# Fill matmuls on TensorE between the last norms of an eight-core decoder, and after its first load

### What does this kernel compute?

```python
def reference(x, ctx, ...):
    x = _layernorm(x + _L0_attn_ref(x, ...))         # 6 layers: softmax of q and k, k^T v, q (k^T v), w_out
    x = _layernorm(x + _L0_xattn_ref(ctx, x, ...))   # masked self-attention, cross-attention, FFN; post-norms
    x = _layernorm(x + _L0_ffn_ref(x, ...))          # relu(x w1 + b1) w2 + b2, residual, norm
    return x
```

### What was edited?

TensorE's program alone is changed. Four fills come after the first 24, behind a wait for the tile `own` (the tokens, first load of all). Twelve fills come before the transpose of `forward_features(1, 0)`, three between it and `forward_hidden(1, 0)`. The other new or moved calls have a count of 0, and the four that stood before `forward_features(1, 1)` stay.

```diff
     pe.wait_ge(s.fill_set, 1)
     keep_warm(1, 1, 24)
+    pe.wait_ge(s.own_in, 16)
+    keep_warm(1, 1, 4)
     pe.wait_ge(s.ident_set, 2)
...
     attention_out(1, CROSS)
+    keep_warm(1, 3, 8)
+    keep_warm(0, 3, 4)
     forward_features(1, 0)
+    keep_warm(0, 3, 3)
     forward_hidden(1, 0)
+    keep_warm(0, 3, 0)
     forward_features(0, 1)
+    keep_warm(0, 3, 0)
     forward_out(1, 0)
+    keep_warm(1, 3, 0)
     forward_hidden(0, 1)
+    keep_warm(1, 3, 0)
     forward_out(0, 1)
     keep_warm(0, 3, 4)
+    keep_warm(1, 3, 0)
     keep_warm(0, 3, 0)
+    forward_features(1, 1)
     keep_warm(0, 3, 0)
-    keep_warm(1, 3, 0)
-    keep_warm(1, 3, 0)
-    forward_features(1, 1)
     forward_hidden(1, 1)
     forward_out(1, 1)
+    keep_warm(0, 3, 0)
```

### What does the profiler show before the change?

One profiled execution on the slowest core, in us unless ns is written; L12 is line 12 of the kernel. 1 busy time (PEld: TensorE's weight loads), 2 busy tenths in 40 slices (PEclk: granted clock), 3 DMA queues, 4 the chain that ended last, 5 costly groups with the idle time before them and its releaser, 6 DMA issues.

```text
span 108.1 us, 1931 instructions; the slowest of 8 cores (105.4 to 108.1 us)
## 1 busy us (share of the span) xinstructions
PE 83.2 (77%) x630; PEld 61.7 (57%) x632; DVE 60.3 (56%) x210; ACT 59.4 (55%) x212; POOL 35.0 (32%) x92
## 2 busy tenths in 40 slices
PE   5946988898888988884989966967967983797810
PEld 4735776576676756754457344544625772796700
DVE  1065666766657677556386099188278327126571
ACT  3215656767567564471099379769859920622500
POOL 7773433422136422655200005004003104704631
PEclk9999999999999999999999999999999999769997
DMA  1999995000000000000000000000000000000001
GB/s 29 251 258 303 297 258 215 0 9 3 0 0 0 0 0 6 0 0 0 0 0 6 0 0 0 3 3 0 6 0 0 0 0 0 6 0 0 0 0 49
DMA packets 1606, 4.60 MB, mean 43 GB/s; under 512 B 182, under 2 KB 700, under 8 KB 1468
## 3 DMA queue, kind: packets, MB, share of 16 engines
q1 hardware_dynamic: 1440, 4.21, 13.6%
q10 hardware_dynamic: 156, 0.27, 1.1%
HBM read 4.34 MB, written 0.13 MB: 41 GB/s over the span
## 4 chain that ended last, share of the span: by engine, by line
PE 48%; DVE 21%; ACT 13%; issue 6%; POOL 5%; DMA 4%; POOLq 1%
PE psum L782 16%; PE psum L779 6%; ACT prob L713 6%; ACT ek L622 5%; PE psum L824 5%; DVE hT L418 4%; DMA own<-in_own 4%; PE psum L930 4%; PE psum L949 4%; POOL rstd L336 4%; PE psum L993 3%; DVE nkmax L423 3%; DVE negmax L504 3%; PE psum L936 2%; DVE stats L494 2%
## 5 line engine op out<-in xcount | busy, mean ns | idle before, releaser
L713 ACT ACTIVATE prob<-psum,negmax 128x128 f32<-128x128 f32 x64 | 17.3, 421 | 9.0 <-DVE negmax L504 9.0
L336 POOL TENSOR_TENSOR rstd<-mv,minus_half 128x1 f32<-128x1 f32 x12 | 6.6, 552 | 38.5 <-DVE mv L496 38.5
L504 DVE TENSOR_REDUCE negmax<-psum 128x4 f32<-128x512 f32 x16 | 10.3, 678 | 10.4 <-PE psum L930 10.4
L266 POOL TENSOR_TENSOR rstd<-var,minus_half 128x1 f32<-128x1 f32 x12 | 6.6, 550 | 23.0 <-DVE var L394 23.0
L622 ACT ACTIVATE ek<-psum,nkmax 128x128 f32<-128x128 f32 x12 | 4.4, 367 | 12.4 <-DVE nkmax L423 12.4
L936 PE MATMUL psum<-ident,prob 128*128 128x128 f32 x64 | 9.9, 278 | 1.1 <-ACT prob L713 0.6
L787 PE MATMUL psum<-fill 128*128 128x256 bf16 x58 | 9.0, 311 | 1.2 <-DVE fill L376 1.2
L936 PEld LDWEIGHTS psum<-ident,prob 128*128 128x128 f32 x64 | 7.2, 142 | 2.5 <-ACT prob L713 2.5
L787 PEld LDWEIGHTS psum<-fill 128*128 128x128 bf16 x58 | 6.3, 112 | 3.3 <-DVE fill L376 1.2
L418 DVE TENSOR_SCALAR hT<-psum,own 128x128 f32<-128x128 f32 x12 | 4.9, 409 | 5.6 <-PE psum L779 5.6
L782 PE MATMUL psum<-w_layer,hT 128*128 128x128 f32 x24 | 5.9, 326 | 2.7 <-DVE hT L418 2.7
(11 more groups left out here) (126 smaller groups left out, 196.6 us busy)
## 6 DMA issues: line engine op xcount, KB each, us to landing
w_layer<-in_w_layer SPq DMA_DIRECT2D x1, 1024.0 KB, 8.6
w<-in_w SPq DMA_DIRECT2D x2, 512.0 KB, 14.5
row<-in_rows SPq DMA_DIRECT2D x1, 896.0 KB, 13.2
w_att<-in_w_att SPq DMA_DIRECT2D x1, 512.0 KB, 10.3
w_layer<-in_w_layer ACTq DMA_DIRECT2D x1, 256.0 KB, 5.1
w_layer<-in_w_layer SPq DMA_DIRECT2D x1, 256.0 KB, 5.4
own<-in_own SPq DMA_DIRECT2D x1, 144.0 KB, 4.5
context<-in_context SPq DMA_DIRECT2D x1, 128.0 KB, 9.5
```

The costliest lines, as they stand in the source:

```text
L266: pool.tensor_tensor(m.rstd[b][:, :], m.var[b][:, 1:2], m.minus_half[:, :], ALU.pow).then_inc(s.rstd_done[b], 1)
L336: pool.tensor_tensor(m.rstd2[b][:, :], m.mv[b][:, 1:2], m.minus_half[:, :], ALU.pow).then_inc(s.rstd2_done[b], 1)
L504: dve.tensor_reduce(m.negmax[b][:, HS * r:HS * r + HS], m.banks[b][:, r, :].rearrange("p (j n) -> p j n", j=HS), AX.X, ALU.max, negate=Tru ...
L713: last = act.activation(m.prob[b][:, h, :], m.banks[b][:, r, P * j:P * j + P], ACT.Exp, bias=m.negmax[b][:, h:h + 1])
```

### How fast was the old version?

| | before |
|---|---|
| time, median of 2 runs | 110.31 us (110.16 to 110.47) |
| profiled execution, its own time | 109.89 us |
| span of the slowest core (core 6) | 108.1 us |
| spans of cores 0 to 7 | 107.2, 105.5, 107.6, 106.9, 107.5, 105.6, 108.1, 105.4 us |
| mean granted TensorE clock of cores 0 to 7 | 0.975, 0.991, 0.976, 0.975, 0.975, 0.993, 0.978, 0.992 |
| TensorE matmuls, busy | 83.2 us (77%), 630 instructions |
| VectorE, ScalarE, GpSimd busy | 60.3, 59.4, 35.0 us |
| chain that ended last, by engine | PE 48%, DVE 21%, ACT 13%, issue 6%, POOL 5%, DMA 4% |

### What happened to the run time?

Run time went down by 0.94%.

The changed kernel takes 108.85 us (median of 27 runs, 108.02 to 110.3), the kernel before 110.01 us in the same comparison (26 runs). The ratio is 0.9906 with a 95% interval of 0.9881 to 0.9932: faster by 0.9%, which is within 2%. The profiled execution took 108.05 us against 109.89 us, with a span of the slowest core (now core 1) of 106.3 us against 108.1 us.

A forecast was written before the change was run, and what follows sets the result against it. TensorE, busy at the 1.2 GHz level in the last stage, was taken to bound the end; removing only the clock's fall gave 110.31 - 1.54 = 108.8 us, 1.4% faster, with a range of 108.1 to 110.2 us.

The forecast's parts named there:

- The main cause: Last stage: core 6's clock falls to 0.50 after 1.74 us TensorE idle; filling removes the fall on all five cores.
- The fills between the norms are free: Around the yn transpose: twelve fills take at most 1.8 us of about 1.74 us idle, three at most 0.45 of 0.64.
- 110.31 - 1.54: Kernel time before, less core 6's excess over core 7 from yn transpose to last product's end (11.30 against 9.76 us): 108.8 us.
- The four behind the first load lie in the 1.56 us before the first transpose, off the path: Kernel start: the four added fills fit the 1.56 us before the first transpose and so lie off the path.
- no fill takes back a late load: Core 6's remaining 1.2 us behind core 7, already there at the yn transpose (91.70 against 90.53 us), stays.

### Why was the prediction right, and where it was off?

It foretold 108.8 us, and 108.85 us was measured; its gain of 1.4% was too large by half, as the ratio is 0.9906.

**The main cause.** The gain comes from the clock's fall that the twelve fills take away. The forecast said that TensorE's 1.74 us of idle ahead of the yn transpose is followed by a fall to the 1.2 GHz level while TensorE bounds the end, and that filling the wait keeps the clock up on all cores. That was right. In the kernel before, five of eight cores had a granted clock of 0.50 in the last stage, and took 11.18 to 11.32 us from the yn transpose to the last product's end; the other three took 9.75 or 9.76 us. In six profiled executions with the twelve fills all 48 cores took 9.75 to 9.77 us, with no fall in that stage. With the fills of the end taken out and the four behind the first load kept, six of eight cores fell again, and the kernel took 1.0034 times the time before. With the twelve alone the clock held on all eight cores.

**The fills between the norms are free.** Right: twelve took 1.47 us of 1.74 us, three 0.49 us of 0.64 us (a little over the 0.45 us forecast), and the instructions behind them still waited for their operands. No use of the three is shown: with the twelve alone the clock held as well, and the ratio was within 0.13% of that with both, measured side by side.

**The mis-sized term.** "110.31 - 1.54" took the loss of one core, core 6, for the gain. The slowest core of one execution had there both the latest load and one of the largest losses. Eleven falls were seen in two executions, and they cost from 10.64 - 9.76 = 0.88 us to 11.32 - 9.76 = 1.56 us, 1.33 us in the mean. The difference of the medians is 110.01 - 108.85 = 1.16 us, and the ratio makes it 0.0094 x 110.01 = 1.03 us. The seven falls that began 0.6 to 1.4 us behind the start of the yn transpose cost 1.40 to 1.56 us, the four that began 2.0 to 2.3 us behind it 0.88 to 1.15 us. And the slowest core may be one that falls late or not at all: with the fills of the end taken out, the slowest core lost 1.12 us, and the next slowest, whose first statistics on the loaded tokens began at 6.88 us, nothing. That this makes the whole difference is argued from two executions, not shown. Further runs also put the kernel before at 110.01 us, 0.3 us below the two known at the time; from there the same sum gives 108.47 us. So it was luck that the predicted time came within 0.1 us.

**The step that failed.** "The four behind the first load lie in the 1.56 us before the first transpose, off the path" was read from core 6, the one core of eight whose load came late enough to leave such a gap; the others had 0.46 us or less. In the profiled execution after the change seven of eight first transposes came 0.36 to 1.35 us behind xn, the tile that they read, where 0.14 to 0.38 us was usual before. In a second execution of the same kernel only two of eight did, at 0.48 and 0.92 us. How much a core is held back depends on its load and on its clock, as a fill took 0.21 us until the granted clock rose and 0.11 us from then on. In the first of these executions the rise came at 4.55 us on the one core that was not held back, and at 7.19 us on the two that ended last, at 106.3 us, held back by 1.35 and 0.81 us. The next to end, 0.2 us before them, was the core with the latest load, so the four cost the end of that execution about 0.2 us (an estimate from these spans). It is no more for two reasons. A core whose transpose is over 0.8 us late takes 84.2 to 84.3 us from there to the yn transpose instead of 84.6 us, and so gets some 0.35 us back. And a core with a load late enough is not held back and ends late anyway: with twelve fills there instead of four, the core held back by 1.74 us ended at 106.6 us, and a core that started 0.15 us after its xn, but had the latest load, ended last at 107.4 us. Two measurements with the four gave ratios of 0.9906 and 0.9909, two without them 0.9935 and 0.9871: no cost or gain shows in these.

**What stayed.** The prediction said that no fill takes back a late load. That holds: with the last stage equal on all cores, what separates them is when the first transpose starts. With the four first fills taken out, the core that ended last at 107.5 us began its first statistics, which read the loaded tokens, at 6.24 us, and those that ended at 105.4 us at 4.0 to 4.1 us.

**Why five cores of eight.** In the kernel before, the same 1.74 us of idle ended in a fall on five cores and in none on three, and the falls began anywhere from 91.4 to 93.1 us, 0.7 to 1.4 us behind the start of the yn transpose. The page "TensorE: Matmul & The Clock Gate" of the Trainium skill (Part 1, "What's actually happening") says that the chip's watch over TensorE runs freely and is not reset when a kernel starts. The spread of the falls fits that, though no run here shows the watch itself.

### What carries over to other kernels?

When some cores of one execution are slower with a lower granted clock, measure the same stage on a core that kept its clock: the difference is the price of the fall. Do not take the gain from the slowest core's loss: here that was 1.54 us, the mean of eleven falls 1.33 us, and the gain 1.03 to 1.16 us. Then fill the wait that ends just before the fall, and count the fills so that they end before the operand comes. Check a claim that fills are hidden on all cores and in more than one execution, as the slack ahead of a transpose that waits for a load differs from core to core, and only the core that ends last counts.

### What did the runs show that was not expected?

**The first fills run at the low level.** On core 1 of the changed kernel the last fourteen of the 28 first fills took 3.19 us with the tail, about 0.21 us each, and near the end of the kernel twelve took 1.47 us, about 0.11 us each. The views of the profile give a granted clock of 1.00 for all this time, but the trace's record of the clock has no entry before its first rise. That rise stands at 7.19 us on core 1, where every one of the 28 had begun, and at 4.55 us on core 7, where the steps from one fill to the next go from 0.21 to 0.11 us at 4.56 us; the same fourteen took 1.90 us there. So the price of a fill near the start cannot be taken from fills near the end. In the same section the page "TensorE: Matmul & The Clock Gate" of the Trainium skill says: "the default state is throttled, and activity releases the throttle". The lengths of the fills and the recorded rises agree with it.

**The clock can fall at the start as well.** Without the four first fills it stood at 0.50 in the rows from 8 to 10 us on a core whose first transpose followed 1.99 us of idle, and that core took 85.21 us instead of 84.6 us to the yn transpose. With the four and no fills at the end, one core with a load at 6.88 us fell all the same, and took 85.04 us. Twenty-four cores of three executions with both kinds of fills showed no such fall, but none of them had a load later than 6.08 us, so it is not shown that the four prevent it.

**The longest runs differ.** Over all measurements, none of the 58 runs with fills behind the first load took over 110.9 us. Of the 28 runs with the fills of the end and none behind the first load, seven took 111.5 to 112.7 us, each with one core at a mean clock of 0.960 to 0.963; of the 79 runs of the kernel before, 22 took over 111 us. The ratios above leave such runs out, and no trace of one was kept, so whether and how the four fills do this stays open.
